# One attention and feed-forward layer: projections moved into the loop over heads, batch by batch

## What was changed

The loop over heads is written out (no hardware loop) and ordered by batch. Between the heads of one batch, TensorE makes the projections of the next and the output projection of the batch before, all through one PSUM bank. The queries are spread by small DMAs onto a buffer that was zeroed once. The weighing takes four heads together, each with its own 32 columns of the array. The sums of the softmax come from the exponential's accumulator; they are inverted, widened by GpSimd, turned by TensorE and multiplied in once a batch. VectorE copies one turned probability in four. The second layer norm and the scaling of the feed-forward weights also run between the heads.

```diff
+        S_BANKS, T_BANKS, O_BANKS, F_BANK = (0, 1, 2), (3, 4), (5, 6), 7
+        DVE_COPIES = 2
+        def copied_by_dve(n):
+            return n % GH == DVE_COPIES
+        Q_STEP, K_STEPS, V_STEPS, R_STEP, WO_STEP, XT_STEP = 0, (2, 4), (6, 8, 10), 5, 12, 14
...
+            def spread_q(b, f):
+                u = b % 2
+                for j in range(GH):
+                    for s in range(2):
+                        sp.dma_start(qm[64 * s + DK * j:64 * s + DK * (j + 1), u, f, j].bitcast(F32),
+                                     qnat[64 * f + DK * j:64 * f + DK * (j + 1), u].bitcast(F32)).then_inc(qm_loaded[u][f], 16)
...
+            sp.wait_ge(relrow_stored, 16)
+            load_bias(0)
+            sp.wait_ge(q_high, 1)
+            sp.wait_ge(q_low, 1)
+            sp.wait_ge(fill_done, 4)
+            spread_q(0, 0)
+            spread_q(0, 1)
+            for g in range(1, NG):
+                load_bias(g)
...
-            with nc.gpsimd.Fori(1, B) as b:
-                for g in range(NG):
-                    select_heads(g, b * NG + g)
-                    add_mask(b, g, b * NG + g)
...
+            for k in range(NH // 2):
+                b, p = k // (H // 2), k % (H // 2)
+                add_mask(k)
+                if p == 4 and b >= 1:
+                    widen_sums(b - 1)
...
+                if p == 4 and b + 2 < B:
+                    context_low(b + 2)
...
-                for t in range(NT):
-                    mm = nc.tensor.matmul(o, v_st[:, u, t, pair, second * HW:(second + 1) * HW],
-                                          pT[:, j % 4, t * TQ:(t + 1) * TQ],
-                                          start=(not second and t == 0), stop=(bool(second) and t == NT - 1))
+            def weigh(gg):
+                b, f, e = gg // NG, gg % NG // 2, gg % 2
+                copied(GH * gg + GH - 1)
...
+                for t in range(NT):
+                    for j in range(GH):
+                        mm = nc.tensor.matmul(bank[O_BANKS[b % 2]][32 * j:32 * (j + 1), f * TQ:(f + 1) * TQ],
+                                              v_sb[:, b % 2, t, f * GH + j, DK * e:DK * e + 2 * DK],
+                                              pT[:, (GH * gg + j) % 8, t * TQ:(t + 1) * TQ],
+                                              start=(e == 0 and t == 0), stop=(e == 1 and t == NT - 1))
+                mm.then_inc(o_ready, 1)
...
+            scores(0)
+            scores(1)
+            for n in range(NH):
+                b, h = n // H, n % H
+                bk = bank[F_BANK]
+                if n + 2 < NH:
+                    scores(n + 2)
+                turn_prob(n)
+                if n % GH == 1 and n > GH:
+                    weigh(n // GH - 1)
+                if b + 1 < B:
+                    if h == Q_STEP:
...
+                        project_q(b + 1, bk)
+                    if h in K_STEPS:
...
+                        project_k(b + 1, m, bk)
+                    if h in V_STEPS:
...
+                        project_v(b + 1, t, bk)
+                if b >= 1 and h == R_STEP:
+                    spread_sums(b - 1)
+                if b >= 1 and h == WO_STEP:
...
+                    project_out(b - 1, bk)
...
+            def exponent(n):
...
+                nc.scalar.activation(prob[:, n % PSLOTS, 0:TK], prob[:, n % PSLOTS, 0:TK], ACT.Exp,
+                                     bias=nmax[:, n % PSLOTS:n % PSLOTS + 1], scale=-1.0,
+                                     accum_out=sums[:, b % 2, 8 * f + 2 * j + e:8 * f + 2 * j + e + 1]).then_inc(prob_ready, 1)
...
+            for n in range(NH):
+                b, h = n // H, n % H
+                bk = bank[F_BANK]
+                exponent(n)
+                if n > 0 and not copied_by_dve(n - 1):
+                    copy_prob(n - 1)
+                if b + 1 < B:
+                    if h == Q_STEP + 1:
+                        queries_high(b + 1, bk)
+                    if h - 1 in K_STEPS:
+                        keys_high(b + 1, K_STEPS.index(h - 1), bk)
+                    if h - 1 in V_STEPS:
+                        values(b + 1, V_STEPS.index(h - 1), bk)
...
-                for h in range(GH):
-                    ins = nc.vector.tensor_scalar(qm[:, u, 1, h, :], ql[:, bass.ds(i, 1), :].rearrange("p a n -> p (a n)").bitcast(F32),
-                                                  hmask_sb[:, h:h + 1], None, ALU.mult)
...
-                nc.vector.reciprocal(rsum[:, u, :], o[:, 0:TQ]).then_inc(rsum_done, 1)
...
+            for n in range(NH):
+                b, h = n // H, n % H
+                bk = bank[F_BANK]
+                biased(n)
+                if n > 1 and copied_by_dve(n - 2):
+                    copy_prob(n - 2)
...
+                if b >= 1 and h == R_STEP + 3:
+                    divide_by_sums(b - 1)
+                if b >= 1 and h == WO_STEP + 1:
+                    add_residual(b - 1)
...
+                if b % 2 and b // 2 < 3 and h in (SCALE_STEP, SCALE_STEP + 2):
+                    weight_scales(b // 2, (h - SCALE_STEP) // 2)
+                if b % 2 == 0 and 0 < b // 2 < 4 and h == ROUND_STEP:
+                    round_weights(b // 2 - 1)
```

## What the kernel has to compute

```python
def _L0_xattn_ref(src, dst, mask, Wq, Wk, Wv, Wo, rel_bias):      # B=8, T_q=100, T_k=361, 16 heads of 16
    q = (dst @ Wq.T).reshape(B, T_q, H, D_K)
    k = (src @ Wk.T).reshape(B, T_k, H, D_K)
    v = (src @ Wv.T).reshape(B, T_k, H, D_K)
    scores = jnp.einsum('bqhd,bkhd->bhqk', q, k) + bias[None]     # bias from 32 buckets of k - q
    scores = jnp.where(mask, scores, -1000000000.0)
    attn = jax.nn.softmax(scores, axis=-1)
    out = jnp.einsum('bhqk,bkhd->bqhd', attn, v).reshape(B, T_q, H * D_K)
    return out @ Wo.T

def _L0_ffn_ref(x, w_gate, w_up, w_down):                         # weights in 4 bits by blocks of 32
    x = act_qdq(x)                                                # 16 bits, one scale of the whole tensor
    up = act_qdq(x @ lpbq_dequant(w_up).T)
    gate = act_qdq(x @ lpbq_dequant(w_gate).T)
    gate = act_qdq(gate * fixed_qdq_u16(jax.nn.sigmoid(gate)))
    o = act_qdq(gate * up)
    return o @ lpbq_dequant(w_down).T

x = x + _L0_xattn_ref(ctx_1024, _layernorm(x), mask, Wq, Wk, Wv, Wo, rel_bias)
x = x + _L0_ffn_ref(_layernorm(x), w_gate, w_up, w_down)
```

## The kernel as it stood

| what | number |
|---|---|
| time, median of 3 runs | 377.1 us (376.85 to 377.38) |
| span of the profiled execution | 375.1 us |
| its instructions | 6952 |
| busy: TensorE, VectorE, ScalarE, GpSimd | 302.4, 315.7, 206.6, 169.5 us |
| 100 to 150 us: TensorE, VectorE, ScalarE, GpSimd busy | 50.0, 48.7, 32.8, 31.4 us of 50 |
| 40 to 60 us: TensorE, VectorE, ScalarE, GpSimd busy | 15.0, 17.5, 8.3, 11.6 us of 20 |
| 280 to 300 us: TensorE, VectorE, ScalarE, GpSimd busy | 9.1, 14.1, 5.8, 5.8 us of 20 |
| 340 to 375 us: TensorE, VectorE, ScalarE, GpSimd busy | 17.2, 24.6, 10.0, 0.4 us of 35 |
| chain that ended last, by engine | TensorE 66%, VectorE 15%, issue 9%, ScalarE 4% |
| VectorE, multiplying queries with the mask (L831) | 128 times, mean 787 ns |
| VectorE, bias and row minimum (L897) | 128 times, mean 515 ns |
| ScalarE, copy of a turned probability (L701) | 128 times, mean 399 ns |
| VectorE, reciprocal of the sums (L907) | 32 times, mean 774 ns |

### Profiler output for the unedited kernel

One profiled execution on the slowest core, in us unless ns is written; L12 is line 12 of the kernel. 1 busy time (PEld: TensorE's weight loads), 2 busy tenths in 40 slices (PEclk: granted clock), 3 DMA queues, 4 the chain that ended last, 5 costly groups with the idle time before them and its releaser, 6 DMA issues.

```text
span 375.1 us, 6952 instructions
## 1 busy us (share of the span) xinstructions
PE 302.4 (81%) x2014; PEld 261.7 (70%) x2014; DVE 315.7 (84%) x706; ACT 206.6 (55%) x437; POOL 169.5 (45%) x155
## 2 busy tenths in 40 slices
PE   0399479989999999999999999994995399700493
PEld 0399469568888888888888888883884399700493
DVE  1349997989999999999999999999487646999953
ACT  3189246357666676666766667662512345949201
POOL 1548649247576575766757667575034000000000
PEclk9999888999999999999999999997898589955599
DMA  7985400000000000000000000000000000000002
GB/s 229 299 316 128 121 2 0 0 2 1 3 0 0 0 0 0 0 0 0 0 0 0 0 0 0 0 0 0 0 2 1 0 2 1 0 0 0 0 2 87
DMA packets 6749, 11.20 MB, mean 30 GB/s; under 512 B 563, under 2 KB 4643, under 8 KB 6636
## 3 DMA queue, kind: packets, MB, share of 16 engines
q1 hardware_dynamic: 6096, 10.42, 9.3%
q10 hardware_dynamic: 560, 0.33, 0.3%
q0 software_dynamic: 80, 0.29, 0.3%
HBM read 10.19 MB, written 0.85 MB: 29 GB/s over the span
## 4 chain that ended last, share of the span: by engine, by line
PE 66%; DVE 15%; issue 9%; ACT 4%; POOL 2%; DMA 2%; SPq 0%; DVEq 0%; POOLq 0%; ACTq 0%
PE bank L486 22%; PE bank L466 17%; PE bank L506 11%; PE bank L597 4%; PE bank L588 4%; PE bank L428 3%; PE bank L438 3%; PE bank L445 2%; DVE wscale L808 2%; DMA region_ctx<-in_ctxT 2%; DVE part L1059 1%; DVE wmax L806 1%; DVE region_k L862 1%; DVE region_k L860 1%; DVE region_ctx L1049 1%
## 5 line engine op out<-in xcount | busy, mean ns | idle before, releaser
L688 ACT ACTIVATE region_ctx<-region_ctx,nmax 100x361 f32<-100x361 f32 x128 | 76.4, 597 | 56.6 <-DVE nmax L897 56.6
L349 POOL TENSOR_TENSOR region_ctx<-region_bias,mask_add 100x722 f32<-100x722 f32 x64 | 96.9, 1536 | 0.0
L486 PE MATMUL bank<-region_w,region_x 121*64 121x100 f32 x768 | 94.2, 260 | 0.0
L831 DVE TENSOR_SCALAR qm<-region_q,hmask_sb 128x100 fp32r (+1 forms) x128 | 93.1, 787 | 0.0
L486 PEld LDWEIGHTS bank<-region_w,region_x 121*64 121x64 f32 x768 | 69.3, 138 | 12.5 <-issue 0.4
L466 PE MATMUL bank<-region_k,qm 128*100 (+1 forms) x256 | 73.1, 369 | 1.2 <-ACT region_q L657 1.2
L897 DVE CUSTOM_DVE_ANT_0 region_ctx<-bank,region_ctx 100x361 f32<-100x361 f32 x128 | 63.4, 515 | 6.9 <-PE bank L466 4.4
L506 PE MATMUL bank<-ident_sb,region_ctx 100*121 100x100 f32 x384 | 60.7, 267 | 5.8 <-ACT region_ctx L688 5.8
L506 PEld LDWEIGHTS bank<-ident_sb,region_ctx 100*121 100x121 f32 x384 | 57.8, 187 | 8.2 <-ACT region_ctx L688 6.4
L334 POOL TENSOR_TENSOR qm<-region_q,hmask_sb 128x400 fp32r<-128x400 f32 x32 | 27.3, 854 | 70.8 <-PE bank L466 65.1
L701 ACT COPY region_w<-bank 121x300 f32<-121x300 f32 x128 | 51.1, 399 | 14.5 <-PE bank L506 14.4
(11 more groups left out here) (102 smaller groups left out, 365.3 us busy)
## 6 DMA issues: line engine op xcount, KB each, us to landing
region_ctx<-in_ctxT SPq DMA_DIRECT2D x8, 363.0 KB, 10.8
region_bias<-rel_row SPq DMA_DIRECT2D x1, 2256.2 KB
x_sb<-in_x SPq DMA_DIRECT2D x1, 800.0 KB
out_y<-x_sb SPq DMA_DIRECT2D x4, 200.0 KB
region_ffw<-in_w_gate SPq DMA_DIRECT2D x1, 768.0 KB, 13.0
region_ffw<-in_w_up SPq DMA_DIRECT2D x1, 768.0 KB, 15.0
region_ffw<-in_w_down SPq DMA_DIRECT2D x1, 768.0 KB, 15.0
region_w<-in_wqT SPq DMA_DIRECT2D x1, 512.0 KB, 10.3
```

What stands on the lines that cost most here:

```text
L349: nc.gpsimd.tensor_tensor(mbias[:, g % 2, h:h + GH // 2], bias_sb[:, g * GH + h:g * GH + h + GH // 2, :], mask_add[:, bass.ds(b, 1), :].to ...
L486: mm = nc.tensor.matmul(o, v_st[:, u, t, pair, second * HW:(second + 1) * HW], pT[:, j % 4, t * TQ:(t + 1) * TQ], start=(not second and t ...
L688: nc.scalar.activation(prob[:, j % 4, 0:TK], prob[:, j % 4, 0:TK], ACT.Exp, bias=nmax[:, j % 4:j % 4 + 1], scale=-1.0).then_inc(prob_ready, 1)
L831: ins = nc.vector.tensor_scalar(qm[:, u, 1, h, :], ql[:, bass.ds(i, 1), :].rearrange("p a n -> p (a n)").bitcast(F32), hmask_sb[:, h:h + 1 ...
```

## Forecast, written ahead of the run

The prediction took TensorE to bound the loop, at 22.5 us a batch with ScalarE close at over 20 us. Front 27, loop 198 and tail 102 us sum to 327 us; it said 325 us, between 306 and 347 us.

## On the chip

Slower: a run takes 16.9% more time than it did.

The changed kernel takes 441.9 us (median of 4 runs, 440.2 to 444.4) against 377.2 us before: a ratio of 1.169, with a 95% interval of 1.164 to 1.175. It is 17% slower.

The account below looks back on a forecast made before the run.

Parts of the forecast that it names:

- The front: Before the loop over heads: first scores at 27 us instead of heads beginning at 77.3 us, taking 50 us off.
- The weighing: In each head: four column tiles of 32 run side by side, 0.2 to 0.25 us a head instead of 0.66 us.
- The tail: Behind the loop: output projection and layer norm of seven batches go, the last batch's serial chain stays; 102 of 111 us remain.
- The loop: Loop over heads: 132 us of heads plus 46 us of seven batches' projections, 178 us; 198 us with 20 us added.
- the allowance: In the loop: 2.5 us a batch, 20 us, added for TensorE and ScalarE nearly equally full, in order, sharing one bank.
- The strongest way to the other side: In the loop: tiles don't overlap, bank handovers behind ScalarE's queued copies stall each batch 3 us more; about 385 us; slower 0.04.
- the handover the prediction had in mind: In the loop: the one bank between all projections is handed over, with ScalarE's copies queued behind exponentials; 3 us more a batch.

## Review

### Why the prediction was wrong

The prediction was 325 us and faster with a chance of 0.95. The kernel took 441.9 us. The main cause is the order of one DMA queue. SyncE waits for a batch's queries, issues sixteen small DMAs to spread them, about 10 us of issuing, and only then the load of the context that ScalarE wants two heads after those queries. ScalarE takes its work in order and so holds every exponential behind that load, and TensorE, GpSimd and VectorE run dry in turn. With the context's load put ahead of that wait and of the small DMAs, and nothing else changed, the kernel took 376.8 us: 65 us of the loss came back, all that the change had lost against the kernel before, while ScalarE's wait for the context fell from 74.5 to 13.5 us. With only half of the small DMAs, and the order of the change, it took 410.0 us, and ScalarE's wait was 43.0 us.

The Trainium skill, "DMA: Bandwidth & Descriptors", section "Issuing engines are not separate DMA queues", says that the time a sequencer takes to initiate a DMA is usually small relative to the DMA itself. Here the trace differs: an issue of a small DMA held the queue for 0.63 us, where the DMA landed 1.9 us from its issue, and sixteen in a row took 10.0 us.

Step by step:

- **The front.** The prediction had the first scores at 27 us. They came at 26.6 us, 50.7 us earlier than before. Right.
- **The weighing.** It put four column tiles at 0.2 to 0.25 us a head, in place of 0.66 us. They took 0.65 us for four heads, 0.16 us a head. Better in size, and the mechanism fits: 24 matmuls take the time that six took. The Trainium skill, "TensorEngine Tiling (Array Packing)", section "Theoretical Speedup", gives up to 4 times for a small dimension of 32 or less. The trace agrees in size, with 0.66 over 0.16 us a head. The kernel before had 64 columns and one head at a time, and no run changes one of the two alone, so the share of each is not shown.
- **The tail.** It put 102 us behind the loop. The last weighing ends at 344.6 us of a span of 440.5 us, so 96 us follow. Within 6 us, though by luck in part: it counted on 111 us behind the old loop and a saving of 9 us, but that loop ended at 273 us and not at 264 us, so 102 us followed it already before the change, and the saving was 6 us.
- **The loop.** This is the step that failed. It summed TensorE's work to 178 us and added "2.5 us a batch, 20 us" for two engines so close, in order, with one bank between all projections: 198 us. The loop took 318 us (26.6 to 344.6 us). TensorE was busy for 195 us of it, 17 us over the sum, and idle for 123 us, where the allowance was 20 us. The allowance was a guess for engines that are nearly full. The cost came from engines that were not full, each in order behind a wait that was not theirs. The prediction went over the queue of ScalarE and the shared PSUM bank, and never followed SyncE's queue: who needs the context, when, and what is issued before it. It could have been read from the source of the change: in SyncE's loop over batches the wait for the queries (`sp.wait_ge(q_high, b + 1)`) and both calls of `spread_q` stand ahead of `load_ctx(b + 1)`, which ScalarE needs two heads later.
- **The strongest way to the other side.** It named tiles that don't overlap and ScalarE's copies behind exponentials, 385 us. Neither made the loss: four heads were weighed in 0.65 us, and ScalarE was held by a load ahead of its exponentials.

Of the 120 us by which the loop went over 198 us, 65 us are the context's load behind the small DMAs. Two more stalls of the same kind were measured on top of the kernel with that load first, each alone. GpSimd waited for VectorE's layer norm ahead of the widening of the sums, for which TensorE stood; with the widening first the kernel took 361.9 us, 14.9 us less. The third batch's context stood behind the first batch's spread and three bias windows; with that load before them it took 365.4 us, 11.4 us less. The two together were not run; if they add, they leave 120 - 65 - 15 - 11 = 29 us, about 4 us a batch. That rest is not settled. With the context's load first, a batch without a first layer norm in it took 27.4 to 28.9 us and had TensorE busy for 23.0 to 23.2 us (the prediction had 22.5 us), ScalarE 18.6 to 18.7, VectorE 16.4 to 17.1 and GpSimd 17.5 to 18.0 us. So TensorE was idle for 4.3 to 5.9 us a batch, where the allowance was 2.5 us, and all but 0.2 us of that it waited for an exponential. The longest such wait, about 2.5 us, comes behind the projection of the keys: VectorE stands for ScalarE's copy of the keys from the one PSUM bank (L810), the next head's bias stands behind it, and so do the exponential and the turning (L422). These lines show it in the third batch of the kernel with the context's load first:

```profile
113.00 0.53 DVE L810 TENSOR_TENSOR region_k<-bank,region_k 64x361 fp32r<-64x361 f32 x1 [2.29 <-ACT region_k L649]
...
115.42 0.56 PE L422 MATMUL bank<-ident_sb,region_z 100*121 100x100 f32 x3 [2.46 <-ACT region_z L665]
```

That is the handover the prediction had in mind, so its mechanism is there, at a few us a batch. It was read from the trace; no run took it away.

The clock went along with the waits. From 100 to 150 us TensorE's granted clock was 0.72 in the changed kernel, and 0.89 with the context's load first. Before the change it was 1.00 from 100 to 200 us, where TensorE was busy all the time. Its busy time in the loop, 195 us, is near what it was before (190 us), though the weighing had shrunk: the projections moved in, and part of the work ran at half the clock behind the waits (0.50 from 186.8 to 193.0 us, behind one of them).

### What to carry to other kernels

When a schedule is written out by hand, follow each queue that issues DMAs as one follows an engine: for each load, ask what is issued before it, what that waits for, and which engine, in order, will stand at it. A load that needs nothing of the present batch belongs ahead of the waits for that batch; here that move alone was worth 65 us of 442 us. An engine that is half idle can still set the time, when a wait for something remote stands ahead of work that others need.

### What the runs showed of the hardware

- A small DMA from SBUF to SBUF (16 partitions, 25 KB) took SyncE 0.59 us of issuing (median of 128, 0.51 to 0.95 us); it landed 1.9 us from issue. Sixteen held the queue for 10.0 us, from 172.16 us, and in that time the DMA engines were 14% busy.
- The accumulator of the exponential is read by an instruction of its own on ScalarE, 189 ns each and 24.2 us in 128. The copy behind it starts 0.09 us after it (169.64 and 169.73 us), so these lengths overlap and the reads cost ScalarE less than their sum.
- Behind TensorE's idle 11.6 us the granted clock was 0.50 from 186.8 to 193.0 us, the last 2.5 us of it with TensorE busy all the time.
